# Softmax sums one slot behind the exponentials, and everything after them one slot sooner

### Which function is being tuned?

```python
x = x + attention(layernorm(x))          # x: (4, 512, 256)
#   qkv = x @ W_qkv + b_qkv;  coef = q k^T / sqrt(16), causal
#   attn = softmax(coef);     att = attn v;  att @ W_out + b_out
h = layernorm(x)
gate = silu(h @ ((wq_gate - 128) * s_gate[:, None]).T)
up = h @ ((wq_up - 128) * s_up[:, None]).T
x = x + (gate * up) @ ((wq_down - 128) * s_down[:, None]).T
```

### What does the change do?

The sums, with the divisions and transposes that follow in the same slot, come 5 slots behind the scores in place of 6, and the value products 8 in place of 9. The steps of a half follow, as they are placed by `LAG_PV`. The next batch's first norm and its projections are placed one slot sooner too. No instruction is added or taken away, and the order of the steps within a slot is the same.

```diff
-    LAG_MAX, LAG_SUB, LAG_EXP, LAG_SUM, LAG_PV = 2, 3, 4, 6, 9
+    LAG_MAX, LAG_SUB, LAG_EXP, LAG_SUM, LAG_PV = 2, 3, 4, 5, 8
     LAST = N + LAG_PV + 18
...
-    QKV_SLOT = {"XT": 4, "K0": 5, "Q0": 7, "K1": 8, "Q1": 9, "V0": 12, "V1": 13}
-    NORM1_SLOT = 1
+    QKV_SLOT = {"XT": 3, "K0": 4, "Q0": 6, "K1": 7, "Q1": 8, "V0": 11, "V1": 12}
+    NORM1_SLOT = 0
     HALF_SLOT = {"heads_out": LAG_PV + 8, "OT": LAG_PV + 9, "W": LAG_PV + 10, "res": LAG_PV + 11, "FT": LAG_PV + 13,
                  "gate": LAG_PV + 14, "down": LAG_PV + 17, "y": LAG_PV + 24}
```

### What does the profiler show before the change?

How to read it: one execution, slowest core, us unless ns; L and a number is a source line. 1 busy time by engine, 2 the same in 40 slices (tenths; PEclk the granted TensorE clock), 3 DMA queues, 4 the chain that set the end, 5 groups by cost and what they waited for, 6 DMA issues and landing times.

```text
span 366.8 us, 6576 instructions
## 1 busy us (share of the span) xinstructions
PE 247.6 (67%) x2064; PEld 172.4 (47%) x2064; DVE 317.8 (87%) x1523; ACT 266.6 (73%) x475; POOL 15.2 (4%) x22
## 2 busy tenths in 40 slices
PE   0744446654357786867759775959596766588996
PEld 0312122422224565545536564646465644467874
DVE  5675889999899799999698999999989999994642
ACT  1499999966998997666998978667889685343220
POOL 6010000000100000001000000000000000000000
PEclk9965566756655999696978998898879997899999
DMA  6700054443335252434244444443544345443000
GB/s 181 266 19 1 16 79 79 82 92 72 72 72 94 60 91 56 91 73 101 51 80 80 95 80 78 79 104 66 78 82 102 59 73 96 92 87 75 0 30 29
DMA packets 93155, 28.55 MB, mean 78 GB/s; under 512 B 85888, under 2 KB 92608, under 8 KB 93120
## 3 DMA queue, kind: packets, MB, share of 16 engines
q1 hardware_dynamic: 92096, 27.87, 38.0%
q10 hardware_dynamic: 1024, 0.27, 0.4%
HBM read 4.00 MB, written 2.10 MB: 17 GB/s over the span
## 4 chain that ended last, share of the span: by engine, by line
DVE 54%; PE 19%; ACT 18%; issue 4%; DMA 2%; POOL 1%; SPq 0%; ACTq 0%; DVEq 0%
DVE folded_sum L605 12%; DVE probs L618 9%; DVE probs L596 8%; PE ps_f L829 7%; PE ps_y L842 6%; ACT probs L354 5%; DVE fold_b L574 3%; DVE hid L632 3%; DVE gated L626 3%; ACT xn L375 3%; DVE stats L456 2%; PE ps_s L797 2%; DVE fold_c L577 2%; DVE minus_top L588 2%; ACT probs L391 2%
## 5 line engine op out<-in xcount | busy, mean ns | idle before, releaser
L354 ACT CAST probs<-ps_s 128x512 bf16<-128x512 f32 (+1 forms) x176 | 85.8, 557 | 39.3 <-PE ps_s L800 23.4
L797 PE MATMUL ps_s<-k_alone,q_dense 128*128 128x128 bf16 (+3 forms) x256 | 74.7, 372 | 46.4 <-ACT probs L354 46.1
L362 ACT ACTIVATE probs<-probs 128x512 bf16<-128x512 bf16 (+1 forms) x64 | 82.0, 1281 | 2.5 <-DVE probs L596 2.0
L605 DVE SCALAR_TENSOR_TENSOR folded_sum<-probs 128x64 bf16<-128x64 bf16 (+3 forms) x256 | 67.5, 318 | 4.3 <-ACT probs L362 4.3
L618 DVE TENSOR_SCALAR probs<-probs,rtotal 128x128 bf16<-128x128 bf16 (+3 forms) x256 | 65.1, 294 | 0.1
L797 PEld LDWEIGHTS ps_s<-k_alone,q_dense 128*128 128x128 bf16 x256 | 27.2, 112 | 76.5 <-ACT probs L354 63.8
L829 PE MATMUL ps_f<-x1T,wg 128*128 128x256 bf16 (+1 forms) x288 | 43.9, 293 | 28.1 <-DVE hid L632 27.9
L842 PE MATMUL ps_y<-wd_i,hid 128*128 128x256 f32 (+1 forms) x192 | 56.8, 425 | 0.0
L596 DVE TENSOR_SCALAR probs<-probs,minus_top 128x512 bf16<-128x512 bf16 (+2 forms) x192 | 48.0, 312 | 0.0
L800 PE MATMUL ps_s<-mask,ident 128*128 128x128 bf16 x192 | 47.3, 256 | 0.0
L829 PEld LDWEIGHTS ps_f<-x1T,wg 128*128 128x128 bf16 (+1 forms) x288 | 28.1, 106 | 39.9 <-DVE hid L632 33.1
(11 more groups left out here) (89 smaller groups left out, 317.7 us busy)
## 6 DMA issues: line engine op xcount, KB each, us to landing
out<-y_out SPq DMA_DIRECT2D x8, 256.0 KB, 2.9
k_alone<-k_dense SPq DMA_DIRECT2D x64, 16.0 KB, 1.8
probsT<-probs SPq DMA_TRANSPOSE x64, 3.7
x_sb<-in_x SPq DMA_DIRECT2D x1, 768.0 KB, 8.5
wg_i<-in_wq_gate SPq DMA_DIRECT2D x1, 704.0 KB, 9.1
wu_i<-in_wq_up SPq DMA_DIRECT2D x1, 704.0 KB, 8.6
wd_i<-in_wq_down SPq DMA_DIRECT2D x1, 640.0 KB, 9.0
wqkv<-in_w_qkv SPq DMA_DIRECT2D x1, 384.0 KB, 6.1
```

Of the source, the lines that this page charges most:

```text
L354: nc.scalar.copy(unit_cols(m)[:, w * i:w * (i + 1)], ps_s[:, k % RING, 0:w]).then_inc(scores_out, 1)
L362: nc.scalar.activation(unit_cols(m), unit_cols(m), ACT.Exp, scale=SCALE).then_inc(exp_done, 1)
L605: done = nc.vector.scalar_tensor_tensor(folded_sum[:, h, 0:w], v[:, 0:w], 1.0, v[:, w:2 * w], ALU.mult, ALU.add, accum_out=total[:, m % U, ...
L797: done = nc.tensor.matmul(bank[:, w * j:w * (j + 1)], q_dense[:, b % 2, h // 8, P * qt:P * qt + P], k_alone[:, b % 2, h, 0:w], start=(qt > ...
```

### How fast was the old version?

| what | value |
|---|---|
| time, median of 2 executions | 366.29 us (364.1 to 368.47) |
| profiled execution, its own time | 368.65 us |
| its span | 366.8 us |
| DVE busy | 317.8 us, 87% |
| ACT busy | 266.6 us, 73% |
| PE busy | 247.6 us, 67% |
| share of DVE on the chain that ended last | 54% |
| share of PE and of ACT on that chain | 19% and 18% |

### Faster or slower?

The edit cost 2.3% of the run time.

The changed kernel took 374.62 us (median of 11 executions, 372.47 to 376.28), the kernel before 365.27 us (10 executions, 364.1 to 369.36). By the medians it is 9.35 us slower. The ratio of the means, 374.3 to 365.9 us, is 1.0231, with a 95% interval of 1.0191 to 1.027.

The account below looks back on a forecast made before the run. The prediction took VectorE to set the pace where the change acts. From 366.3 us it took off 2.5 (filling) and 1.5 (buffers) and added 5 (waits), giving 367.3; it forecast 367 us, range 361 to 374 us.

Parts of the forecast that it names:

- within 2%: The prediction's middle outcome for the whole kernel, no change that counts, given a chance of 0.79.
- some 8 waits of 0.6 to 1 us: Two to three sum waits in each of three batches where gates and projections meet, net of waits replaced: about 5 us.
- the two waits that it read off the trace: Sums begun at 200.90 and 206.04 us before the change would wait for exponentials until 202.34 and 207.00: 1.4 and 1.0 us.
- The step that failed: In slots without gate product and projections, ScalarE is ahead by more than a slot's remainder, so nothing waits there.
- The gain in the filling: While the pipeline fills, one unit's sum, division and accompanying projection work fit into VectorE's idle time, saving about 2.5 us.
- The gain of the buffers: Transposed buffers come free one slot sooner; of ScalarE's 7.4 us waiting for them, 1.5 us was taken as saved.
- given the drain nothing: At the kernel's end the last units and last half keep their distance, so the drain was to save nothing.

### Why was the prediction wrong in size, and in where the waits fall?

**The main cause.** The kernel became slower, 374.62 us against 365.27, because a sum on VectorE, the engine that sets the pace, now needs an exponential that ScalarE makes at the end of the slot just before. Put back to two slots, with all else of the change left in, the sums waited 0.8 us in place of 17.4, and the kernel took 364.35 us. With sums that read a constant tile, and the wait left to the divisions 2 us later, it took 365.83 us, with every step in the slot of the change. With the sums alone moved (and a fifth transposed buffer) it took 385.53 us.

**The forecast.** It was 367 us, range 361 to 374, and no change that counts. The time came out 7.6 us above it and 0.6 us past the upper end. The ratio of 1.0231, interval 1.0191 to 1.027, lies at the border of "within 2%".

**The wait was foreseen, sized at half, and expected in other slots.** The prediction charged about 5 us net, as some 8 waits of 0.6 to 1 us for an exponential that ScalarE makes behind the tanh. That product is 4.8 to 8 us, and the sum took its low end. With the wait pushed 2 us back (the constant tile) the changed kernel took 365.83 us. With the sums put back it took 364.35 us; in the trace of that, the drain, from the last unit's sum to the end, is 2.1 us shorter too. So the term was worth some 9 to 10 us. Only three sums waited behind a tanh, 0.52, 1.38 and 0.43 us, 2.3 us in all. Of the two waits that it read off the trace, 1.4 and 1.0 us, neither came: those two sums began after their exponentials without idle time. A neighbouring unit waited 1.38 us, for an exponential of 1.95 us and not the one of 0.63 us that was read; that the two numbers agree is luck.

**The step that failed** is that in slots without a gate product and without projections ScalarE is ahead and nothing waits. Of the 9.8 us that sums waited after 60 us, 7.5 us (1.64, 3.54 and 2.31 us) fell in three such slots, one in each of three batches. In the slot before them ScalarE has four copies of scores, the scaling of the second norm, a round trip to TensorE for its transpose, and behind all this the largest exponential: 6.0 us from the first copy to the end in the one at 193 us. The change itself built this queue. Before it, the largest exponential came right behind the copies, at 186.00 us, and the second norm's round trip fell in the next slot, with the smallest exponential. The change moved the second norm one slot sooner against the scores, into the slot with the largest; the prediction doesn't ask what a moved step comes to lie beside. With the sums put back to two slots and the same queue no sum waited there, and the one at that place began 0.03 us after its exponential. With one slot and the second norm in its old place these three sums waited 0, 1.38 and 0 us, though others waited more. So the short distance is what costs, and the queue says in which slots.

An estimate of that exponential from the Trainium skill, page "ScalarE: Activation LUTs", section "What ACT_TABLE_LOAD costs", is 1.89 us: the page gives 186 ns plus 0.833 ns a column for an activation with immediate scale and bias, here for 2048 columns. The trace agrees, with 1.91 us.

**The gain in the filling, 2.5 us, did not come.** VectorE had idle time there, but the sums moved into it had no input yet: those of the first two units waited 4.06 and 3.50 us, where before only the first waited, 4.3 us. VectorE was busy 47.0 us from 20 to 80 us in place of 49.9, and the sum of the 13th unit began at 92.49 us, not sooner than before the change (92.03). Idle time of an engine takes work forward only if what the work needs is there.

**The gain of the buffers, 1.5 us, did not come from them.** ScalarE's wait for transposed buffers went from 7.4 us to none, and the kernel was slower; with the sums put back it was 9.9 us, and the kernel was at its fastest. Less of this wait did not go with a shorter time. All of the change without the sums gained 1.8 us by the medians (ratio 0.9958, interval 0.9926 to 0.999); in the one trace of it the drain is 2.1 us shorter, from 366.8 - 327.42 = 39.4 to 364.5 - 327.24 = 37.3 us. The prediction had given the drain nothing, and rightly for the change itself, where it stayed at 39.4 us.

**What stays open.** The two traces account for 3.9 us of the 9.35, and those of the changed kernel and of the one with the sums put back for 6.2 of 10.3 us; the rest is that executions of one kernel differ by 3 to 5 us and the traced ones lay on unlucky sides. What makes them differ was not found. TensorE's clock doesn't account for the loss: at one and the same mean granted clock, 0.826 of full speed, it is 9.4 to 10.8 us (374.62 to 375.46 against 364.7 to 365.24 us). Nor is it settled how much of the loss is the plain wait and how much comes of the hidden product being held up behind the waiting sum: with the hidden product ahead of the sum the sums waited 7.1 us less, but the kernel took 377.14 us, as the new order has costs of its own.

### What carries over to other kernels?

In a kernel that runs in slots, the distance between two engines' steps is a buffer against the worst slot, not the mean one. Before taking a slot out, list for each slot where the producer's instruction ends, and look first at those with a round trip to a third engine ahead of it. If other steps move too, make the list for the new order: where large and small units take turns, a move by one slot puts a step beside a unit of the other size. A start 0.03 us behind its input without any idle time has no slack left, and with a slot less it turns into a wait. And idle time in the filling was worth nothing here to a step whose input is made by the engine that is the bottleneck there.

### What did the runs show of the hardware?

On VectorE, behind a gate product of 128x256 f32 that takes 0.42 us, an operation that doesn't need its result starts 0.34 us after it, and one that waits for the result starts 0.46 us after it. The Trainium skill, page "VectorE: DVE Perf Modes", section "The DRAIN you can't avoid", has eight copies take the same time whether or not each signals a semaphore. This case doesn't contradict that: the gate product signals in both orders, and the 0.12 us go with the wait for its result. Both orders of the same 1523 instructions differ by 4.6 us in busy time (317.4 and 322.0 us), of which 37 such pairs make 4.4.
